# Attention values and row sums from one product per head, with the halves sorted afterwards

### What is the reference?

```python
# x (8, 256, 256), ctx (8, 77, 256), 16 heads of 16
scores = jnp.einsum('bhqd,bhkd->bhqk', q, k) / jnp.sqrt(jnp.float32(HD))
scores = jnp.where(m == 0, jnp.float32(-1000000000.0), scores)
attn = jax.nn.softmax(scores, axis=-1)
out = jnp.einsum('bhqk,bhkd->bhqd', attn, v)
out = out.transpose(0, 2, 1, 3).reshape(b, -1, D)
return out @ wo_kernel + wo_bias
```

### Which lines change?

The padding of the value weights is ones instead of zeros: even heads have [v, ones], odd heads [ones, v]. Each head is multiplied by its own probabilities once, even heads into the left 256 columns of the bank, odd heads into the right. So the left half holds values in the lower 16 of each 32 rows and sums in the upper 16, and the right half the reverse. ScalarE copies the bank to `pv_sums` in SBUF; VectorE overwrites the upper rows of both halves from the bank with predicated copies, so that one half holds all values and the other all sums, each sum in the other head's rows. The reciprocal is then moved to its own rows by a shuffle of lanes, before the multiply. The bank counts as free after the predicated copies (before: after the multiply).

```diff
-            const(V.memset(v_pad[:], 0.0))
-            const(V.memset(ones_pad[:], 0.0), True)
-            const(V.memset(ones_pad[:, 0, 0:HD], 1.0))
-            V.memset(ones_pad[:, 1, HD:RB], 1.0).then_inc(pads_ok, 1)
+            V.memset(v_pad[:], 1.0).then_inc(pads_ok, 1)
...
+            def copy_values(b, g):
+                act.wait_ge(p_pv, G * b + g + 1)
+                wait(act, e_o, G * (b - 1) + g + 1)
+                nc.scalar.copy(pv_sums[:, g].rearrange("p c s -> p (c s)"), pv_bank(b, g)[:]).then_inc(e_pv, 1)
...
             for b in STEPS:
                 if exists(b):
                     exponential(b, 0)
+                if exists(b - 1) and b < B:
+                    copy_values(b - 1, 1)
+                if exists(b):
                     exponential(b, 1)
                 if exists(b + 2):
                     ctx_and_quarter(b + 2)
+                if exists(b):
+                    copy_values(b, 0)
+                if b == B - 1:
+                    copy_values(b, 1)
+                if exists(b + 2):
                     values(b + 2)
...
             def normalise(b, g):
                 bank = pv_bank(b, g)
-                dve.wait_ge(p_pv, G * b + g + 1)
-                wait(dve, e_o, G * b + g)
-                V.reciprocal(recip_rows[:], bank[:, S:2 * S]).then_inc(s_recip, 1)
-                dve.wait_ge(s_recip, G * b + g + 1)
+                of = G * b + g
+                upper_lanes = upper[:].to_broadcast([P, S])
+                dve.wait_ge(e_pv, of + 1)
...
+                V.copy_predicated(pv_sums[:, g, 1], upper_lanes, bank[:, 0:S]).then_inc(s_pick, 1)
+                V.copy_predicated(pv_sums[:, g, 0], upper_lanes, bank[:, S:2 * S]).then_inc(s_pick, 1)
+                dve.wait_ge(s_pick, 2 * of + 1)
+                wait(dve, s_own, of)
+                V.reciprocal(recip_rows[:], pv_sums[:, g, 1]).then_inc(s_recip, 1)
+                dve.wait_ge(s_recip, of + 1)
+                wait(dve, e_o, of)
+                V.stream_shuffle(recip_own[:], recip_rows[:], mask=[(lane + HD) % RB for lane in range(RB)]).then_inc(s_own, 1)
+                dve.wait_ge(s_own, of + 1)
+                dve.wait_ge(s_pick, 2 * of + 2)
                 wait(dve, p_o, b)
-                V.tensor_tensor(o_t[:, g], bank[:, 0:S], recip_rows[:], ALU.mult).then_inc(e_o, 1)
+                V.tensor_tensor(o_t[:, g], pv_sums[:, g, 0], recip_own[:], ALU.mult).then_inc(e_o, 1)
...
                 for s in range(2):
                     for j in range(J):
-                        mm(bank[RB * j:RB * (j + 1), 0:S], v_pad[:, b % 3, H // G * g + 2 * j + s],
-                           probs[0:SK, g, j, s], start=s == 0, stop=s == 1)
-                for s in range(2):
-                    for j in range(J):
-                        ins = mm(bank[RB * j:RB * (j + 1), S:2 * S], ones_pad[:, s],
-                                 probs[0:SK, g, j, s], start=s == 0, stop=s == 1)
+                        ins = mm(bank[RB * j:RB * (j + 1), s * S:(s + 1) * S], v_pad[:, b % 3, H // G * g + 2 * j + s],
+                                 probs[0:SK, g, j, s])
                 ins.then_inc(p_pv, 1)
```

More of the change, by code:

```diff
@@ L86, in xattn_moe @@
         add_rows_of = sb("add_rows_of", [P, H, SK], BF16)
-        ones_pad = sb("ones_pad", [SK, 2, RB])
+        upper = sb("upper", [P, 1], I32)
         expert_of_p = sb("expert_of_p", [P, 2])
@@ L117, in xattn_moe @@
         recip_rows = sb("recip_rows", [P, S])
+        recip_own = sb("recip_own", [P, S])
         o_t = sb("o_t", [P, G, S])
@@ L191, in xattn_moe @@
         xe = sb("xe", [P, 2, NM, D])
+        pv_sums = xe[:].rearrange("p a m d -> p (a m d)")[:, 0:2 * G * S].rearrange("p (g c s) -> p g c s", g=G, c=2)
         xe_t = sb("xe_t", [P, KD, CAP])
@@ L223, in xattn_moe @@
             "scores_ps", "max_ok", "max_hi_ok", "max_mid_ok", "addend_ok", "addend_t_ps", "addend_t_ok"))
-        p_t, e_exp, p_pv, s_recip, e_o = (sem(n) for n in (
-            "scores_t_ps", "probs_ok", "pv_ps", "recip_ok", "o_t_ok"))
+        p_t, e_exp, p_pv, e_pv, s_pick, s_recip, s_own, e_o = (sem(n) for n in (
+            "scores_t_ps", "probs_ok", "pv_ps", "pv_copied", "pv_picked", "recip_ok", "recip_moved", "o_t_ok"))
         p_o, e_x2, s_bn2, s_mv2, s_add2, s_rs2, s_x2b, e_z, p_zt, e_zt, p_lg, e_lg = (sem(n) for n in (
@@ L228, in xattn_moe @@
             "z_t_ok", "logits_ps", "logits_ok"))
-        dve_b = sem("dve_b")
+        dve_b, upper_ok = sem("dve_b"), sem("upper_ok")
         keys_ready, keys_ps, keys_ok, e_ok, gates_ready, gates_ps, gates_ok = (sem(n) for n in (
@@ L730, in normalise @@
                 bank = pv_bank(b, g)
-                dve.wait_ge(p_pv, G * b + g + 1)
-                wait(dve, e_o, G * b + g)
-                V.reciprocal(recip_rows[:], bank[:, S:2 * S]).then_inc(s_recip, 1)
-                dve.wait_ge(s_recip, G * b + g + 1)
+                of = G * b + g
+                upper_lanes = upper[:].to_broadcast([P, S])
+                dve.wait_ge(e_pv, of + 1)
+                if of == 0:
+                    dve.wait_ge(pool_const, POOL_CONSTS)
+                    V.tensor_scalar(upper[:], part_i[:, 0:1], HD, None, ALU.bitwise_and).then_inc(upper_ok, 1)
+                    dve.wait_ge(upper_ok, 1)
+                V.copy_predicated(pv_sums[:, g, 1], upper_lanes, bank[:, 0:S]).then_inc(s_pick, 1)
[8 more added lines that the diff above has]
+                dve.wait_ge(s_pick, 2 * of + 2)
                 wait(dve, p_o, b)
-                V.tensor_tensor(o_t[:, g], bank[:, 0:S], recip_rows[:], ALU.mult).then_inc(e_o, 1)
+                V.tensor_tensor(o_t[:, g], pv_sums[:, g, 0], recip_own[:], ALU.mult).then_inc(e_o, 1)
             def back_x2(b):
@@ L1127, in front_ctx @@
                     wait(pe, e_xnt, b)
-                    wait(pe, e_o, G * (b - 2))
+                    wait(pe, s_pick, 2 * G * (b - 2))
                 pe.wait_ge(ld_ctx[b % 2], 16 * (b // 2 + 1))
@@ L1159, in front_xn @@
                 pe.wait_ge(e_ctx, 2 * (b + 1))
-                wait(pe, e_o, G * (b - 2) + 1)
+                wait(pe, s_pick, 2 * (G * (b - 2) + 1))
                 pe.wait_ge(s_xn, b + 1)
@@ L1241, in weighted_values @@
                     pe.wait_ge(e_ctx, 2 * min(b + 3, B))
-                    wait(pe, e_o, G * b)
+                    wait(pe, s_pick, 2 * G * b)
                 elif b == B - 1:
@@ L1246, in weighted_values @@
                     pe.wait_ge(e_xnt, min(b + 3, B))
-                    pe.wait_ge(e_o, G * b + 1)
+                    pe.wait_ge(s_pick, 2 * (G * b + 1))
                 if b == 0 and g == 0:
```

### What does the profiler show before the change?

One profiled execution on the slowest core, in us unless ns is written; L12 is line 12 of the kernel. 1 busy time (PEld: TensorE's weight loads), 2 busy tenths in 40 slices (PEclk: granted clock), 3 DMA queues, 4 the chain that ended last, 5 costly groups with the idle time before them and its releaser, 6 DMA issues.

```text
span 342.9 us, 5236 instructions
## 1 busy us (share of the span) xinstructions
PE 242.8 (71%) x1809; PEld 161.6 (47%) x1809; DVE 190.8 (56%) x693; ACT 77.0 (22%) x160; POOL 75.5 (22%) x103
## 2 busy tenths in 40 slices
PE   1977879999999999999889741223247799993000
PEld 0744446575665756647455531123236577681000
DVE  5444465756758567583654728777776001011686
ACT  2103214042250323413214000000000362320270
POOL 4822010331303122030300220000003303113491
PEclk9999989999999999999958955555555599998555
DMA  7130100120302102010010110000851101203716
GB/s 227 41 106 6 46 2 0 34 81 0 114 0 65 49 0 94 1 63 2 0 63 0 63 62 0 0 1 3 304 216 33 46 3 15 26 3 38 245 38 207
DMA packets 19816, 19.67 MB, mean 57 GB/s; under 512 B 3758, under 2 KB 18988, under 8 KB 19788
## 3 DMA queue, kind: packets, MB, share of 16 engines
q1 hardware_dynamic: 17564, 16.82, 15.5%
q0 software_dynamic: 992, 1.31, 2.4%
q10 hardware_dynamic: 1232, 1.18, 1.1%
HBM read 12.03 MB, written 7.27 MB: 56 GB/s over the span
## 4 chain that ended last, share of the span: by engine, by line
PE 60%; DVE 24%; issue 5%; DMA 4%; POOL 2%; ACT 2%; SPq 1%; DVEq 0%; POOLq 0%; ACTq 0%
PE n_ps L1112 17%; PE bank_a L1112 16%; PE t_ps L1112 15%; PE bank_b L1112 9%; DVE junk L962 4%; DVE neg_max L714 3%; DVE k_quads L703 2%; DVE w_sb L1094 2%; DVE recip_rows L733 2%; DVE z L763 1%; DMA w_sb<-acc_table 1%; DMA bias_rows<-in_L_xattn_wv_bias 1%; PE bank_a L1115 1%; DMA acc_table<-y_out,target_row 1%; PE bank_b L1115 1%
## 5 line engine op out<-in xcount | busy, mean ns | idle before, releaser
L544 ACT ACTIVATE probs<-t_ps 77x512 f32<-77x512 f32 x64 | 32.7, 590 | 49.6 <-PE t_ps L1112 49.6
L733 DVE RECIPROCAL recip_rows<-bank_b 128x256 f32<-128x256 f32 x15 | 26.4, 1757 | 24.3 <-PE bank_b L1112 21.6
L408 POOL TENSOR_TENSOR rs<-mv,eps 128x2 f32<-128x2 f32 x16 | 3.7, 231 | 151.4 <-DVE mv L755 98.3
L714 DVE TENSOR_REDUCE neg_max<-n_ps 128x8 f32<-128x616 f32 x32 | 25.3, 791 | 17.7 <-PE n_ps L1112 17.7
L1112 PE MATMUL n_ps<-counts,same_expert_f 128*128 128x3 f32 x32 | 9.4, 364 | 24.4 <-DVE junk L962 24.3
L1112 PE MATMUL n_ps<-k_quads,q_t 64*128 64x308 f32 x128 | 25.9, 481 | 0.0
L1045 DVE TENSOR_TENSOR y_b<-n_ps,b_bc 128x256 f32<-128x256 f32 (+1 forms) x6 | 2.5, 422 | 41.3 <-PE n_ps L1112 41.3
L1112 PE MATMUL n_ps<-w_sb,probs 128*128 128x256 f32 (+1 forms) x96 | 21.4, 381 | 0.0
L1112 PE MATMUL t_ps<-xe_t,w_sb 128*128 128x320 f32 x64 | 20.1, 477 | 1.0 <-ACT b_t L609 1.0
L1112 PEld LDWEIGHTS n_ps<-counts,same_expert_f 128*128 128x128 f32 x32 | 8.0, 311 | 26.2 <-DVE junk L962 25.8
L460 POOL DMA_INDIRECT xe<-z_table,source_row x6 | 6.3, 1057 | 60.3 <-DVE target_row L1030 59.1
(11 more groups left out here) (249 smaller groups left out, 451.4 us busy)
## 6 DMA issues: line engine op xcount, KB each, us to landing
w_sb<-in_L_ffn_W SPq DMA_DIRECT2D x4, 1024.0 KB, 9.5
x_in<-in_x SPq DMA_DIRECT2D x8, 256.0 KB, 2.8
z_table<-z SPq DMA_DIRECT2D x8, 256.0 KB, 2.2
acc_table<-z SPq DMA_DIRECT2D x8, 256.0 KB, 2.5
w_sb<-acc_table SPq DMA_DIRECT2D x8, 256.0 KB, 4.2
out<-w_sb SPq DMA_DIRECT2D x8, 256.0 KB, 2.3
mask_in<-in_mask_BxSxS_ik SPq DMA_DIRECT2D x8, 77.0 KB, 2.7
ctx_in<-in_ctx SPq DMA_DIRECT2D x8, 77.0 KB
```

The source lines that it names most:

```text
L408: nc.gpsimd.tensor_tensor(rs[:], mv[:, :, 1], eps[:], ALU.add).then_inc(added, 1)
L544: nc.scalar.activation(probs[0:SK, g, j].rearrange("k s q -> k (s q)"), t_ps[0:SK, j], ACT.Exp).then_inc(e_exp, 1)
L714: V.tensor_reduce(neg_max[:, t, g], n_ps[:, :, 0:J * SK].rearrange("p i (m k) -> p i m k", k=SK), AX.X, ALU.max, negate=True).then_inc(s_m ...
L733: V.reciprocal(recip_rows[:], bank[:, S:2 * S]).then_inc(s_recip, 1)
```

### How long did it take before?

| | |
|---|---|
| profiled execution | 344.66 us, span 342.9 us |
| TensorE matmuls (PE) | 242.8 us busy, 71% of the span |
| VectorE (DVE) | 190.8 us, 56% |
| ScalarE (ACT) | 77.0 us, 22% |
| GpSimd (POOL) | 75.5 us, 22% |
| chain that ended last | PE 60%, DVE 24%, issue 5%, DMA 4% |
| PE busy from 120 to 140 us | 19.17 of 20.00 us, granted clock 1.00 |
| DVE busy from 120 to 140 us | 13.16 of 20.00 us |

### Did it help?

Change in run time: +5.8%.

The changed kernel takes 365.68 us in the median of four runs (363.25 to 367.3), beside 345.5 us (345.35 to 345.94) for the kernel before: a ratio of 1.0576 (95% interval 1.05 to 1.0652). The profiled execution took 367.30 us, with a span of 365.5 us.

The account below looks back on a forecast made before the run. TensorE and VectorE were taken to nearly balance, with TensorE waiting for VectorE in a step's second half. Seven steps growing about 0.9 us each add 6.5 us, the end another 2, giving 354 us, range 348 to 360.

Parts of the forecast that it names:

- TensorE's saved work does not decide: Attention steps: 14.9 us of products leave TensorE over 16 products, yet the kernel gets slower; chance of slower 0.83.
- The counter-case: Attention steps: copies prove short or waits overlap, TensorE stays the bound, half or more of 14.9 us goes; faster 0.13.
- The prices of the new operations: After each product: about 0.65 us of ScalarE copy, 0.8 of two predicated copies and 0.4 of shuffle on VectorE.
- Half 0 delays everything behind it by 0.9 us: Behind half 0's products: they end 0.93 us earlier, but the sorting puts VectorE's run to the next step 0.9 later.
- Half 1 ends even, because TensorE waits just as long as its product became shorter: Half 1: queries scaled about 1.9 us later, TensorE arrives 0.9 earlier and waits about 0.9, so no net change.
- A lower granted clock "through new gaps": TensorE's new gaps: a second danger, a lower clock making the kernel slower still; no size or separate chance given.
- Two more at the end, where both halves follow one another: End of the attention stage: both halves follow one another, worth another 2 us of loss.

### Why was the prediction right in direction and wrong in size?

The prediction was 354 us, slower, with 348 to 360 as its range; the kernel took 365.68 us. **The main cause of the loss** is VectorE's sorting (two predicated copies and a shuffle) on the chain that ends each step: with these three left out the kernel took 342.0 us and a step at full clock 20.52; with them a step took 22.64, 2.12 us more. The shorter product alone gave a step of 20.09 instead of 21.03, 0.94 us less, and ScalarE's copy took back 0.43 of it. So a step is 1.61 us longer at full clock. The second cause is TensorE's clock: with its gaps filled by repeated products, the changed kernel took 360.62 us instead of 366.73 us on the same chip, 6.1 us less.

A step is taken from one cast of the addend on ScalarE to the next. Its first part, up to the residual add of the batch before, holds the sorting of that batch's half 1; its second part holds that of the step's own half 0.

- **TensorE's saved work does not decide.** Right. Half of the product's instructions went, 14.9 us were forecast to leave TensorE, and the kernel became slower. The counter-case, 338 us because TensorE stays the bound, did not come; even the product without any sorting gave only 341.91 us beside 344.03. The saving was a little smaller than forecast: a product of 1.86 us became 1.00, not 0.93.
- **The prices of the new operations.** Nearly right. They had been taken from neighbours: 0.8 us for two predicated copies, 0.4 for the shuffle, 0.65 for the copy with its wait. Measured were 0.67 from the first predicated copy to the reciprocal, 0.46 for the shuffle, and 0.59 for the copy itself.
- **Half 0 delays everything behind it by 0.9 us.** The mechanism was right, the size a little small: from the residual add to the end of the addend it was 1.08 (9.90 instead of 8.82). What was missing is the multiply behind the shuffle, which took 0.62 us instead of 0.43 there.
- **Half 1 ends even, because TensorE waits just as long as its product became shorter.** This is the first step that failed. The scaled queries came 1.83 us later in the step (8.64 instead of 6.81 us after the cast), as forecast (1.9). To wait only 0.9 us for them, TensorE would have had to find them ready 1.9 us ahead in the kernel before; they had been ready 1.36 us ahead (120.12 and 121.48 us). With a product that was 0.86 us shorter that makes a wait of 1.33 us; 1.32 was measured, and the half ended 0.53 us later. Over seven steps both halves make 11.3 us, where 6.5 were in the sum.
- **A lower granted clock "through new gaps" as a danger outside the sum.** This is the second step that failed, and the larger: the term was put at nothing, and it belonged in the likeliest case. After a stretch in which TensorE was busy for 1.35 of 3 us, the clock went from 1.00 to 0.50, and three of five steps in a row, 22.64 us long at full clock, took 24.84 to 25.95. Of the 18.75 us by which the seven steps grew, 7.5 are left when the longer chain's 11.3 are taken off; filling the gaps took 6.3 us off the seven steps (158.37 instead of 164.69). The Trainium skill (TensorE: Matmul & The Clock Gate, section "Loop structure matters more than you think") says that matmuls keep the high clock when they follow one another without waits, and shows as a bad loop one that waits for DMA. In this case's steps TensorE waited for no DMA; it waited for VectorE, 1.3 and 1.65 us at a time, and falls came after that. They did not come in every step: three times the clock stayed at 1.00 after the same gap.
- **Two more at the end, where both halves follow one another.** Too small, though the cause was only seen in the trace: from the last cast of the addend to the routing the kernel took 35.35 us instead of 29.97, at a mean clock of 0.69 instead of 0.73. With the predicated copies and the shuffle left out it was 32.41 us there. The two stretches, before and after:

```profile
176.07:206.04 29.97, 22.85 (x192) 15.32 (x191) 14.82 (x54) 5.63 (x11) 4.31 (x6) 0.73 0.11 36
...
193.06:228.41 35.35, 22.93 (x144) 15.88 (x143) 18.10 (x66) 7.28 (x14) 4.31 (x6) 0.69 0.09 30
```

The three terms, in the profiled executions: 18.75 us in the seven steps and 5.4 at the end, less 1.8 us before the first step, make the 22.4 us by which the routing began later (228.41 instead of 206.04). The 1.8 us are not the change's: the kernel with filled gaps, unaltered up to there, began its first step at 27.36 us in one execution and at 29.77 in another. In the forecast stood 6.5 for the steps' chain, nothing for the clock and 2 for the end.

Left open is what the lower clock costs at the end, where the gaps were not filled in any run, and why the same gap is followed by a fall in one step and not in another.

### What carries over to other kernels?

When an engine that is busy for 96% of a step, as TensorE here, hands its consumer the result in a form that needs sorting, follow the consumer to the end of the step before counting the saving: here 0.94 us a step was gained, 0.43 paid for a copy and 2.12 for the sorting, on a VectorE that was busy for only 14.2 of 21 us, but without a gap just where the next step waited for it. Work taken from TensorE while it must then wait can cost its clock as well, so a forecast that opens waits like these (1.3 and 1.65 us a step) should hold a term for that, taken from the steps at either level in the trace.

### What did the runs show of the hardware?

Two operations of VectorE took longer while GpSimd worked on SBUF. In the changed kernel the multiply reads two operands from SBUF, where the old one read one from PSUM; in the step at full clock half 1's took 0.42 us, half 0's 0.62, beside these on GpSimd:

```profile
114.69 1.27 POOL L423 TENSOR_TENSOR x_bo<-x_in,bvo_bc 128x512 f32<-128x512 f32 x1
115.91 1.27 POOL L436 TENSOR_TENSOR x_beta<-x,beta_bc 128x512 f32<-128x512 f32 x1
```

The multiply began at 116.84 and ended 0.28 us after GpSimd did, at 117.46. With the shorter product alone, VectorE's work came earlier against GpSimd's and the two operations that make z met it (GpSimd's second operation ran from 141.87 to 143.14):

```profile
142.28 1.33 DVE L763 TENSOR_SCALAR z<-x,mv,rs 128x256 f32<-128x256 f32 x2
```

They had taken 0.73 together in the kernel before, where they began 0.18 us before GpSimd was done, and 0.72 in the changed one:

```profile
129.95 0.73 DVE L763 TENSOR_SCALAR z<-x,mv,rs 128x256 f32<-128x256 f32 x2
```

The Trainium skill (SBUF — State Buffer, section "SBUF: two separate sides") says that GpSimd and VectorE's operations with two SBUF inputs, or in a mode that uses two ports, share a pair of ports that one of them holds for a whole instruction; two SBUF inputs count only against a GpSimd operation that reads SBUF, as the two above do. The multiply's 0.62 us agrees with it. That z runs in a mode with two ports is not shown here, and no run moved GpSimd's work to try either.
